# A two-layer graph kernel on one core: the merge and node products as plain float32 matmuls

## The chip, the core and the metric

The kernel runs on one core of a Trainium2 chip. The metric is the device time in microseconds (us) of one execution. A profiled execution gives the trace that is read here; its span, from the first to the last instruction, is a little shorter than the device time.

Engines are named as the profile names them: PE is the matmul engine (PEld its weight loads), DVE the vector engine, ACT the scalar engine, POOL GpSimd, SP the engine that issues the large loads.

## What is computed

There are 4096 nodes with 128 features. `adj` is a dense 4096 x 4096 matrix in float32.

```python
h = relu(layernorm(x))
out1 = mlp(2 * (adj @ h),  W1, b1)      # three layers, relu after each; 2 stands for 2 + eps
out2 = mlp(2 * (adj @ x2), W2, b2)
x = x + concat(out1, out2) @ Wm.T + bm              # "merge"
h = relu(layernorm(x))
node = h @ L1_W1                                    # 16 coefficients a node
y = einsum(node, einsum(h, L1_W2))                  # "pair": 16 products of 128 features, weighed and summed
x = x + relu(adj @ y + node @ b)
```

`node @ b` is `h @ (L1_W1 @ b)`, so the kernel takes both `node` and `node @ b` from one product with a matrix of 128 + 16 = 144 columns, called `aux`.

## The kernel before

**Split products.** Most operands are held as two tensors in the reduced float format `F32R`: a `hi` part, which ACT writes as a rounded copy, and a `lo` part, which DVE or POOL writes as the difference. A product is then three matmuls into the same accumulator: hi x hi, hi x lo, lo x hi (`exact`, lines 827 to 829; the layers of the two small networks write the three out by hand, lines 869, 870, 872).

**First pass.** `adj` is read in 8 blocks of 512 columns, and each block in 16 chunks of 256 rows. For every chunk SP loads 512 KB, ACT writes `adj_hi` (L438), DVE writes `adj_lo` (L608), and PE multiplies the chunk with `h` and with `x2`: 2 x 2 x 3 matmuls of 512 columns, into banks 0 and 1. A ring of 4 chunks lies between ACT and DVE on one side and PE on the other. The work on the nodes of block b ("node work") is put between the chunks of block b+1 by a written table, `FIRST_PASS`: the three layers after chunks 1, 2 and 3, `merge` after chunk 5, `turn` (four transposes) after 8, `aux` after 10, and the 16 `pair` banks from 11 on. ACT and DVE do their share three chunks later in their own order (`LAG` = 3), since they run ahead of PE by up to that much. This loop runs seven times (node work of blocks 0 to 6).

**The node work in steps.** ACT takes an accumulator twice: into `act_f32` (L453) and into `act_hi` (L454). DVE subtracts, `act_lo` (L664). This is done for both branches at the start and after each of the three layers. `merge` (L881 to L885) then needs all three tensors, and runs 4 tiles x 2 branches x 3 = 24 matmuls of 128 columns. DVE adds x (L671, `add_residual`) and normalises (L655), PE transposes (L891), ACT writes `h2t_hi` with relu (L473), DVE writes `h2t_lo` (L683), and `aux` (L894 to L901) runs 4 x 3 = 12 matmuls of 144 columns once `h2t_lo` is there. ACT copies its results out (L483, L484). The 48 matmuls of `pair` follow; DVE weighs each of the 16 banks (L694), and POOL sums them to `y` (L397 to L405).

**Second pass.** It multiplies each chunk of `adj` with `y` alone: 2 x 3 matmuls a chunk. Its opening runs blocks 0 and 1 over chunks 0 to 13 first, while the node work of block 7 goes on between them (table `SECOND_PASS`: merge after chunk 8, turn after 12, aux after 14, pair from 15), and then waits for the last pieces of `y`.

**Names in the profile.** It drops buffer numbers, so `act_f` is `act_f32`, `x_new` is `x0_new`, `x_hi` is `x2_hi`. `y_hi` and `y_lo` are the same memory as `h_hi` and `h_lo`, so the second pass shows `h_hi` and `h_lo` too.

Of the kernel before, what the change touches and what calls it, by code (L numbers as in the profile page):

```python
# [6 lines left out]
F32 = mybir.dt.float32  # L22
# [29 lines left out]

def two_layer_graph_kernel(nc, x, adj_t, x2, square_w, small_w, basis_w, row_w, pair_w, out):
# [10 lines left out]
    MERGE = BRANCHES * LAYERS * D  # L64
    SUM_STEPS = QUARTERS + 1


# [9 lines left out]

# [12 lines left out]

# [10 lines left out]
    with ExitStack() as ctx:  # L101
# [6 lines left out]

# [9 lines left out]
        aux_hi = sb("aux_hi", [P, AUX], F32R)  # L118
        aux_lo = sb("aux_lo", [P, AUX], F32R)
# [11 lines left out]
        h2t_lo = sb("h2t_lo", [P, BLOCK], F32R)  # L131
        node = sb("node", [P, TILES, K])
# [7 lines left out]
        with ExitStack() as first_pass:  # L140
            x2_hi = sb("x2_hi", [P, NODE_TILES, D], F32R, first_pass)
            x2_lo = sb("x2_lo", [P, NODE_TILES, D], F32R, first_pass)
            square_hi = sb("square_hi", [P, MERGE + BRANCHES * D], F32R, first_pass)
            square_lo = sb("square_lo", [P, MERGE + BRANCHES * D], F32R, first_pass)
# [21 lines left out]
        x2_raw = prod[:].rearrange("p q k f -> p q (k f)")  # L166

# [14 lines left out]
        square_in = sem("square_in")  # L182
        small_in = sem("small_in")
# [17 lines left out]
        aux_hi_ready = sem("aux_hi_ready")  # L201
        aux_lo_ready = sem("aux_lo_ready")
# [12 lines left out]
        h2t_lo_ready = sem("h2t_lo_ready")  # L215
        aux_done = sem("aux_done")
# [126 lines left out]
        def _(pool):  # L343
# [12 lines left out]
            for g in range(BLOCKS):  # L356
# [4 lines left out]
                if g == 0:  # L361

                    pool.dma_start(act_f32[:].rearrange("p b n -> p (b n)"), square_w).then_inc(square_in, 16)
# [66 lines left out]
        def _(sc):  # L430
# [20 lines left out]
            def take_act(source, br, func, **affine):  # L451
# [40 lines left out]

# [25 lines left out]
            def square_hi_part():  # L518
                sc.wait_ge(square_in, 16)
                nc.scalar.activation(square_hi[:], act_f32[:].rearrange("p b n -> p (b n)"),  # L520
                                     ACT.Copy).then_inc(square_hi_ready, 1)

            def aux_hi_part():
                sc.wait_ge(small_in, 16)
                nc.scalar.activation(aux_hi[:, D:AUX], small[:, 0:K], ACT.Copy).then_inc(aux_hi_ready, 1)
                sc.wait_ge(w1b_done, 1)
                nc.scalar.activation(aux_hi[:, 0:D], bank[2][:, 0:D], ACT.Copy).then_inc(aux_hi_ready, 1)

# [12 lines left out]
                         (12, square_hi_part), (13, lambda: h_hi_part(7)), (14, aux_hi_part)])  # L541
# [26 lines left out]

# [33 lines left out]
        def _(ve):  # L602
# [56 lines left out]
            def act_lo_part(b, n):  # L659

                for br in range(BRANCHES):
                    ve.wait_ge(act_f32_ready[br], b * (LAYERS + 1) + n + 1)
                    ve.wait_ge(act_hi_ready[br], b * (LAYERS + 1) + n + 1)
# [40 lines left out]

# [38 lines left out]
            def square_lo_part():  # L743
                ve.wait_ge(square_hi_ready, 1)
                nc.vector.tensor_tensor(square_lo[:], act_f32[:].rearrange("p b n -> p (b n)"),
                                        square_hi[:].bitcast(F32), ALU.subtract).then_inc(square_lo_ready, 1)

            def aux_lo_part():
                ve.wait_ge(aux_hi_ready, 2)
                nc.vector.tensor_tensor(aux_lo[:, D:AUX], small[:, 0:K], aux_hi[:, D:AUX].bitcast(F32), ALU.subtract)  # L750
                nc.vector.tensor_tensor(aux_lo[:, 0:D], bank[2][:, 0:D], aux_hi[:, 0:D].bitcast(F32),
                                        ALU.subtract).then_inc(aux_lo_ready, 1)

# [10 lines left out]
                         (12, square_lo_part), (13, lambda: h_lo_part(7)), (15, aux_lo_part)])  # L764
# [59 lines left out]
        def _(pe):  # L824
# [14 lines left out]
            def first_pass_chunk(blk, c, before=None):  # L839

                pe.wait_ge(lo_ready, blk * CHUNKS + c + 1)
                if c == 0 and before is not None:
                    pe.wait_ge(act_hi_ready[0], before * (LAYERS + 1) + 1)
# [3 lines left out]
                if c == 0 and before is not None:  # L847
                    pe.wait_ge(act_hi_ready[1], before * (LAYERS + 1) + 1)
# [15 lines left out]
            def mlp_layer(b, layer):  # L864
                for br in range(BRANCHES):
                    w = slice((br * LAYERS + layer) * D, (br * LAYERS + layer + 1) * D)

                    pe.wait_ge(act_hi_ready[br], b * (LAYERS + 1) + layer + 1)
                    nc.tensor.matmul(mlp_acc[br][:], square_hi[:, w], act_hi[:, br, :], start=True, stop=False)  # L869
                    nc.tensor.matmul(mlp_acc[br][:], square_lo[:, w], act_hi[:, br, :], start=False, stop=False)  # L870
                    pe.wait_ge(act_lo_ready[br], b * (LAYERS + 1) + layer + 1)
# [154 lines left out]
```

## Time and profile before

| | us |
|---|---|
| device time, median of 3 runs | 750.79 |
| lowest, highest | 750.55, 751.87 |
| span of the profiled execution | 749.4 |
| median less that span | 1.4 |
| PE busy | 706.0 (94%) |
| DVE busy | 557.1 (74%) |
| ACT busy | 383.6 (51%) |
| POOL busy | 255.6 (34%) |

A matmul's duration in a row is its way through the array, and the next one starts before it has ended; what one costs is the distance between two starts. One line of the program that multiplies in plain float32 shows as two weight loads and two matmuls. The loop of seven blocks begins at about 71 us of the span and takes 65.6 us each time; the node work of block 7 lies at about 531 to 605 us.

### The profile page before, as it was taken

How to read it: one execution, taken by the hardware profiler on the slowest of the kernel's cores; microseconds unless marked ns; L12 is line 12 of the kernel's file. 1: busy time of each engine (PE TensorE's matmuls, PEld its weight loads, DVE VectorE, ACT ScalarE, POOL GpSimd, SP SyncE). 2: the span in 40 equal slices, each digit the busy share in tenths (PEclk: the TensorE clock that was granted, in tenths of full speed). 3: DMA queues.
4: the chain of work that ended last, by engine and by line, in shares of the span. 5: the costliest groups of instructions: out<-in, count | busy, mean ns of one | idle time of the engine just before them, and what ended most of it. 6: DMA issues, size and time to landing. Idle time of an engine off the chain costs nothing.

```text
span 749.4 us, 10808 instructions
## 1 busy us (share of the span) xinstructions
PE 706.0 (94%) x3186; PEld 572.8 (76%) x3186; DVE 557.1 (74%) x736; ACT 383.6 (51%) x493; POOL 255.6 (34%) x213
## 2 busy tenths in 40 slices
PE   3987999999999999999999999999789889999997
PEld 2766888788778878877887887788578668888885
DVE  6899565865666586566658656665999789999996
ACT  5746632543363254336325433632575457777774
POOL 3265007503900750390075039007635920000000
PEclk9999999999999999999999999999999999999999
DMA  9928452545154254515425451583489689999960
GB/s 294 357 89 327 153 167 79 164 137 174 56 174 168 78 163 142 171 56 178 162 79 163 141 172 56 173 300 115 169 272 364 210 294 409 403 381 391 380 260 28
DMA packets 53523, 150.81 MB, mean 201 GB/s; under 512 B 5072, under 2 KB 17392, under 8 KB 53376
## 3 DMA queue, kind: packets, MB, share of 16 engines
q1 hardware_dynamic: 51984, 145.77, 55.8%
q0 software_dynamic: 1520, 4.81, 1.7%
q8 instruction: 8, 0.13, 0.1%
q14 instruction: 11, 0.09, 0.0%
HBM read 144.27 MB, written 6.29 MB: 201 GB/s over the span
## 4 chain that ended last, share of the span: by engine, by line
PE 76%; DVE 13%; issue 4%; ACT 3%; POOL 3%; DMA 1%; DVEq 0%; POOLq 0%; SPq 0%; ACTq 0%
PE bank L827 24%; PE bank L829 24%; PE bank L828 23%; DVE adj_lo L608 6%; DVE normed L655 2%; POOL psums L401 2%; PE bank L872 2%; ACT adj_hi L438 1%; DVE act_lo L664 1%; PE bank L869 1%; PE bank L870 1%; DMA adj_raw<-adj_t 1%; POOL psums L397 1%; ACT normed L510 1%; DVE prod L694 1%
## 5 line engine op out<-in xcount | busy, mean ns | idle before, releaser
L608 DVE TENSOR_TENSOR adj_lo<-adj_raw,adj_hi 128x1024 fp32r<-128x1024 f32 x208 | 283.8, 1388 | 46.2 <-ACT adj_hi L438 41.8
L438 ACT ACTIVATE adj_hi<-adj_raw 128x1024 fp32r<-128x1024 f32 x160 | 169.1, 1061 | 171.3 <-PE bank L829 164.4
L827 PE MATMUL bank<-adj_hi,h_hi 128*128 128x512 f32 x512 | 205.2, 401 | 10.9 <-DVE adj_lo L608 6.5
L829 PE MATMUL bank<-adj_hi,h_lo 128*128 128x512 f32 x512 | 202.0, 394 | 0.0
L828 PE MATMUL bank<-adj_lo,h_hi 128*128 128x512 f32 x512 | 201.4, 393 | 0.0
L694 DVE TENSOR_TENSOR prod<-bank,node 128x512 f32<-128x512 f32 x128 | 85.0, 689 | 63.8 <-PE bank L829 60.2
L827 PEld LDWEIGHTS bank<-adj_hi,h_hi 128*128 128x128 f32 x512 | 97.1, 190 | 37.5 <-DVE h_lo L784 5.7
L827 PE MATMUL bank<-adj_hi,x_hi 128*128 128x512 f32 x256 | 102.9, 402 | 19.2 <-POOL x_lo L359 11.6
L829 PEld LDWEIGHTS bank<-adj_hi,h_lo 128*128 128x128 f32 x512 | 96.8, 189 | 21.4
L828 PEld LDWEIGHTS bank<-adj_lo,h_hi 128*128 128x128 f32 x512 | 97.2, 190 | 19.6
L401 POOL TENSOR_TENSOR psums<-psums,prod 128x512 f32<-128x512 f32 x64 | 103.6, 1619 | 5.5
L829 PE MATMUL bank<-adj_hi,x_lo 128*128 128x512 f32 x256 | 103.0, 402 | 0.0
L828 PE MATMUL bank<-adj_lo,x_hi 128*128 128x512 f32 x256 | 102.4, 400 | 0.0
L388 POOL DMA_DIRECT2D x_kept<-x_new x8 | 4.5, 560 | 266.5 <-ACT node L484 266.5
L827 PEld LDWEIGHTS bank<-adj_hi,x_hi 128*128 128x128 f32 x256 | 48.8, 191 | 31.7 <-issue 11.5
L664 DVE TENSOR_TENSOR act_lo<-act_f,act_hi 128x512 fp32r<-128x512 f32 x64 | 47.2, 751 | 26.4 <-ACT act_hi L454 26.4
L608 DVE TENSOR_TENSOR adj_lo<-more_raw,adj_hi 128x1024 fp32r<-128x1024 f32 x48 | 58.8, 1226 | 6.3
L444 ACT ACTIVATE adj_hi<-more_raw 128x1024 fp32r<-128x1024 f32 x48 | 51.1, 1064 | 14.2 <-PE bank L829 14.2
L828 PEld LDWEIGHTS bank<-adj_lo,x_hi 128*128 128x128 f32 x256 | 48.9, 191 | 11.8
L829 PEld LDWEIGHTS bank<-adj_hi,x_lo 128*128 128x128 f32 x256 | 48.9, 191 | 11.6
L444 ACT ACTIVATE adj_hi<-adj_raw 128x1024 fp32r<-128x1024 f32 x48 | 50.0, 1060 | 12.7 <-PE bank L829 12.7
L397 POOL TENSOR_TENSOR psums<-prod 128x512 f32<-128x512 f32 x32 | 44.0, 1373 | 24.5 <-DVE prod L694 22.4
(98 smaller groups left out, 793.5 us busy)
## 6 DMA issues: line engine op xcount, KB each, us to landing
adj_raw<-adj_t SPq DMA_DIRECT2D x208, 512.0 KB, 4.2
more_raw<-adj_t SPq DMA_DIRECT2D x48, 512.0 KB, 6.0
y<-x SPq DMA_DIRECT2D x8, 256.0 KB, 8.0
prod<-x SPq DMA_DIRECT2D x8, 256.0 KB, 9.1
x_kept<-x_new POOLq DMA_DIRECT2D x8, 256.0 KB, 2.3
node_b_kept<-node_b_new POOLq DMA_DIRECT2D x8, 256.0 KB, 3.0
x<-x_kept SPq DMA_DIRECT2D x8, 256.0 KB, 3.9
node_b<-node_b_kept SPq DMA_DIRECT2D x8, 256.0 KB, 5.0
```

What stands on the lines that cost most here:

```text
L397: nc.gpsimd.tensor_tensor(psums[:], prod[:, 0], prod[:, 1], ALU.add).then_inc(sum_step, 1)
L401: nc.gpsimd.tensor_tensor(psums[:], psums[:], prod[:, q], ALU.add).then_inc(sum_step, 1)
L438: nc.scalar.activation(adj_hi[:, c % RING, :], adj_raw[:, c % RAW_RING, :], ACT.Copy).then_inc(hi_ready, 1)
L444: nc.scalar.activation(adj_hi[:, c % RING, :], long_ring(c), ACT.Copy).then_inc(hi_ready, 1)
L608: nc.vector.tensor_tensor(adj_lo[:, c % RING, :], adj_raw[:, c % RAW_RING, :] if raw is None else raw, adj_hi[:, c % RING, :].bitcast(F32) ...
L655: done = nc.vector.tensor_scalar(normed[:, j, :], rows[:, tiles.start + j, :], mean[:, col], rstd[:, col], ALU.subtract, ALU.mult)
L664: nc.vector.tensor_tensor(act_lo[:, br, :], act_f32[:, br, :], act_hi[:, br, :].bitcast(F32), ALU.subtract).then_inc(act_lo_ready[br], 1)
L694: nc.vector.tensor_tensor(prod[:, q], pair_acc[q][:].rearrange("p (k f) -> p k f", k=QK), coef, ALU.mult).then_inc(prod_done, 1)
L827: nc.tensor.matmul(acc, hi, right_hi, start=start, stop=False)
L828: nc.tensor.matmul(acc, hi, right_lo, start=False, stop=False)
L829: return nc.tensor.matmul(acc, lo, right_hi, start=False, stop=stop)
L872: nc.tensor.matmul(mlp_acc[br][:], square_hi[:, w], act_lo[:, br, :], start=False, stop=True).then_inc(mlp_done[br], 1)
```

## The change

- `merge` takes `act_f32` as it is and the merge weights `wm` in float32: one plain float32 matmul instead of three split ones, 8 in a block for 24.
- `aux` likewise takes a float32 `h2t_f32` and `aux_w`: 4 for 12. ACT writes `h2t_f32` ahead of `h2t_hi`. DVE takes `h2t_lo` from `h2t_f32` instead of from PSUM. `pair` still uses the split `h2t`, and now holds the wait for `h2t_lo` that `aux` had.
- After the third layer, ACT writes `act_f32` only and DVE makes no `act_lo`: two ACT and two DVE instructions fewer a block. The counts that `act_hi_ready` and `act_lo_ready` are compared with change to match.
- At the start, `square_w` has 768 columns instead of 1024 and `merge_w` comes by a DMA of its own on POOL's queue (one more issue); the splitting of the aux weights goes.

```diff
-                nc.scalar.activation(act_hi[:, br, :], source, func, **affine).then_inc(act_hi_ready[br], 1)
+                if split:
+                    nc.scalar.activation(act_hi[:, br, :], source, func, **affine).then_inc(act_hi_ready[br], 1)
...
-                    take_act(mlp_acc[br][:], br, ACT.Relu, bias=small[:, at:at + 1])
+                    take_act(mlp_acc[br][:], br, ACT.Relu, split=layer < LAYERS - 1, bias=small[:, at:at + 1])
...
+                nc.scalar.activation(h2t_f32[:], turned[:], ACT.Relu).then_inc(h2t_f32_ready, 1)
                 nc.scalar.activation(h2t_hi[:], turned[:], ACT.Relu).then_inc(h2t_hi_ready, 1)
...
+                ve.wait_ge(h2t_f32_ready, b + 1)
                 ve.wait_ge(h2t_hi_ready, b + 1)
-                nc.vector.scalar_tensor_tensor(h2t_lo[:], turned[:], 0.0, h2t_hi[:].bitcast(F32), ALU.max,
-                                               ALU.subtract).then_inc(h2t_lo_ready, 1)
+                nc.vector.tensor_tensor(h2t_lo[:], h2t_f32[:], h2t_hi[:].bitcast(F32),
+                                        ALU.subtract).then_inc(h2t_lo_ready, 1)
...
-                            + [(LAG + at["mlp"][n], lambda n=n: act_lo_part(b, n + 1)) for n in range(LAYERS)]
+                            + [(LAG + at["mlp"][n], lambda n=n: act_lo_part(b, n + 1)) for n in range(LAYERS - 1)]
...
-                    pe.wait_ge(act_lo_ready[br], (b + 1) * (LAYERS + 1))
+                    pe.wait_ge(act_f32_ready[br], (b + 1) * (LAYERS + 1))
...
-                        w = slice(MERGE + br * D, MERGE + (br + 1) * D)
-                        done = exact(merged[:, cols], act_hi[:, br, cols], act_lo[:, br, cols], square_hi[:, w],
-                                     square_lo[:, w], start=(br == 0), stop=(br == BRANCHES - 1))
+                        done = nc.tensor.matmul(merged[:, cols], act_f32[:, br, cols], wm[:, br * D:(br + 1) * D],
+                                                start=(br == 0), stop=(br == BRANCHES - 1))
...
-                pe.wait_ge(h2t_lo_ready, b + 1)
+                pe.wait_ge(h2t_f32_ready, b + 1)
...
-                    done = exact(mlp_acc[j // 2][:, at:at + AUX], h2t_hi[:, cols], h2t_lo[:, cols], aux_hi[:],
-                                 aux_lo[:], start=True, stop=True)
+                    done = nc.tensor.matmul(mlp_acc[j // 2][:, at:at + AUX], h2t_f32[:, j * P:(j + 1) * P], aux_w[:],
+                                            start=True, stop=True)
...
+                if n == 0:
+                    pe.wait_ge(h2t_lo_ready, b + 1)
...
-                pool.dma_start(act_f32[:].rearrange("p b n -> p (b n)"), square_w).then_inc(square_in, 16)
+                pool.dma_start(square_raw, square_w).then_inc(square_in, 16)
+                pool.dma_start(wm, merge_w).then_inc(merge_in, 16)
```

Line numbers shift: L827 to L829 become L797 to L799, the merge's matmul is L853 and that of `aux` L867.

On PE, at `merge` in the block loop, before (the first of eight such triples; x2 and h are the operands of the chunk around it, bank4 is `merged`):

```order
L829 MATMUL bank1<-adj_hi,x2_lo 128x512
L877 REGISTER_ALU
L879 ISA [waits act1_lo_ready,act0_lo_ready]
L827 MATMUL bank4<-square_hi,act_hi 128x128 [waits prod_done]
L828 MATMUL bank4<-square_lo,act_hi 128x128
L829 MATMUL bank4<-square_hi,act_lo 128x128
```

and now, up to the chunk that follows:

```order
L799 MATMUL bank1<-adj_hi,x2_lo 128x512
L847 REGISTER_ALU
L849 ISA [waits act1_f32_ready,act0_f32_ready]
L853 MATMUL bank4<-wm,act_f32 128x128 [waits prod_done]
L853 MATMUL bank4<-wm,act_f32 128x128 x7
L811 REGISTER_ALU
L797 MATMUL bank0<-adj_hi,h_hi 128x512 [waits lo_ready]
```

The merge keeps its place; its wait is now for ACT's `act_f32` alone.

On ACT, from the third layer's evacuation in the block loop, before:

```order
L453 ACTIVATE act_f32<-bank2,small 128x512 [waits mlp0_done]
L454 ACTIVATE act_hi<-bank2,small 128x512
L453 ACTIVATE act_f32<-bank3,small 128x512 [waits mlp1_done]
L454 ACTIVATE act_hi<-bank3,small 128x512
L437 REGISTER_ALU [waits raw_full7]
L438 ACTIVATE adj_hi<-adj_raw 128x1024 [waits chunk_used]
```

and now:

```order
L433 ACTIVATE act_f32<-bank2,small 128x512 [waits mlp0_done]
L433 ACTIVATE act_f32<-bank3,small 128x512 [waits mlp1_done]
L418 REGISTER_ALU [waits raw_full7]
L419 ACTIVATE adj_hi<-adj_raw 128x1024 [waits chunk_used]
L415 ISA
```

The second `act_f32` and the `adj_hi` behind it move up by the activations that go.

## Rows read from the trace of the kernel before

**Rows 1.** The page: busy us of each engine, share of the span, instructions.

```profile
PE 706.0 (94%) x3186; PEld 572.8 (76%) x3186; DVE 557.1 (74%) x736; ACT 383.6 (51%) x493; POOL 255.6 (34%) x213
```

**Rows 2.** Stretches: length, busy PE, PEld, DVE, ACT, POOL, PEclk, DMA share, GB/s.

```profile
60.90:64.20 3.30, 3.30 (x9) 2.57 (x8) 3.30 (x2) 1.81 (x3) 3.30 (x3) 0.50 1.02 415
71.40:137.00 65.60, 65.24 (x303) 53.45 (x302) 40.82 (x60) 29.01 (x40) 21.47 (x20) 1.00 0.41 133
137.00:202.60 65.60, 64.58 (x299) 52.69 (x298) 43.83 (x62) 27.76 (x38) 25.59 (x23) 1.00 0.42 136
612.00:740.00 128.00, 127.71 (x575) 105.61 (x574) 118.46 (x105) 99.05 (x97) 0.00 (x0) 1.00 0.89 339
```

**Rows 3.** Timeline of PE at merge: start us, us, engine line op, [idle before].

```profile
91.07 0.40 PE L829 MATMUL bank<-adj_hi,x_lo 128*128 128x512 f32 x1
91.31 0.22 PE L827 MATMUL bank<-square_hi,act_hi 128*128 128x128 f32 x1
91.37 0.27 PE L828 MATMUL bank<-square_lo,act_hi 128*128 128x128 f32 x1
...
93.82 0.27 PE L829 MATMUL bank<-square_hi,act_lo 128*128 128x128 f32 x1
93.93 0.44 PE L827 MATMUL bank<-adj_hi,h_hi 128*128 128x512 f32 x1
```

**Rows 4.** Timeline of PE at aux in the same block.

```profile
108.38 0.28 PE L828 MATMUL bank<-aux_lo,h2t_hi 128*128 128x144 f32 x1
...
109.50 0.27 PE L829 MATMUL bank<-aux_hi,h2t_lo 128*128 128x144 f32 x1
```

**Rows 5.** The one plain float32 matmul, L930: duration ns min/median/max, starts.

```profile
L930 PEld LDWEIGHTS bank<-basis x2: 181/182/184, 33.4 to 33.6; 16*128 16x128 f32 x2
L930 PE MATMUL bank<-basis x2: 270/321/372, 33.4 to 33.7; 16*128 16x128 f32 x2
```

**Rows 6.** Timeline of PE: that matmul, and the four float32 transposes of one block.

```profile
33.45 0.48 PE L930 MATMUL bank<-basis 16*128 16x128 f32 x2
...
102.33 0.60 PE L891 MATMUL bank<-ident,normed 128*128 128x128 f32 x4
```

**Rows 7.** Timeline of block 7 ahead of its merge.

```profile
548.92 0.72 ACT L453 ACTIVATE act_f<-bank,small 128x512 f32<-128x512 f32 x1
...
549.49 0.73 ACT L454 ACTIVATE act_hi<-bank,small 128x512 fp32r<-128x512 f32 x1
...
550.06 0.74 ACT L453 ACTIVATE act_f<-bank,small 128x512 f32<-128x512 f32 x1
...
550.32 1.97 DVE L664 TENSOR_TENSOR act_lo<-act_f,act_hi 128x512 fp32r<-128x512 f32 x2 [0.33 <-ACT act_hi L454]
...
550.75 0.39 PE L829 MATMUL bank<-adj_hi,h_lo 128*128 128x512 f32 x1
...
552.39 0.30 PE L827 MATMUL bank<-square_hi,act_hi 128*128 128x128 f32 x1 [1.25 <-DVE act_lo L664]
```

**Rows 8.** Timeline of block 7 from its residual to its transposes.

```profile
555.29 0.69 DVE L671 TENSOR_TENSOR x_new<-bank,y 128x512 f32<-128x512 f32 x1 [0.58 <-PE bank L829]
...
562.24 0.66 PE L891 MATMUL bank<-ident,normed 128*128 128x128 f32 x4 [1.42 <-DVE normed L655]
```

**Rows 9.** Timeline of block 7's sums on POOL, first and last, and PE behind them.

```profile
570.97 2.20 POOL L397 TENSOR_TENSOR psums<-prod 128x512 f32<-128x512 f32 x1 [1.81 <-DVE prod L694]
...
602.61 1.32 POOL L405 TENSOR_TENSOR y<-psums 128x128 f32<-128x128 f32 x1
...
604.89 0.51 PE L827 MATMUL bank<-adj_hi,h_hi 128*128 128x512 f32 x1 [0.49 <-DVE h_lo L784]
```

**Rows 10.** Timeline of the start: POOL, then the end of block 0.

```profile
15.30 1.80 POOL L359 TENSOR_TENSOR x_lo<-prod,x_hi 128x512 fp32r<-128x512 f32 x1 [1.57 <-ACT x_hi L499]
...
56.78 1.21 DVE L745 TENSOR_TENSOR square_lo<-act_f,square_hi 128x1024 fp32r<-128x1024 f32 x1
...
60.26 0.50 PE L827 MATMUL bank<-adj_hi,x_hi 128*128 128x512 f32 x1 [4.07 <-DVE adj_lo L608]
```

More of the change, by code:

```diff
@@ L50, in plan, with two_layer_graph_kernel @@
     return by_chunk
-def two_layer_graph_kernel(nc, x, adj_t, x2, square_w, small_w, basis_w, row_w, pair_w, out):
+def two_layer_graph_kernel(nc, x, adj_t, x2, square_w, merge_w, small_w, basis_w, row_w, pair_w, out):
     N = x.shape[0]
@@ L63, in two_layer_graph_kernel @@
     PAIRS = BLOCKS // 2
-    MERGE = BRANCHES * LAYERS * D
+    SQUARE = BRANCHES * LAYERS * D
     SUM_STEPS = QUARTERS + 1
@@ L131, in two_layer_graph_kernel @@
         h2t_lo = sb("h2t_lo", [P, BLOCK], F32R)
+        h2t_f32 = sb("h2t_f32", [P, BLOCK])
         node = sb("node", [P, TILES, K])
@@ L142, in two_layer_graph_kernel @@
             x2_lo = sb("x2_lo", [P, NODE_TILES, D], F32R, first_pass)
-            square_hi = sb("square_hi", [P, MERGE + BRANCHES * D], F32R, first_pass)
-            square_lo = sb("square_lo", [P, MERGE + BRANCHES * D], F32R, first_pass)
+            square_hi = sb("square_hi", [P, SQUARE], F32R, first_pass)
+            square_lo = sb("square_lo", [P, SQUARE], F32R, first_pass)
+            wm = sb("wm", [P, 2, BRANCHES * D], F32, first_pass)[:, 0, :]
             act_hi = sb("act_hi", [P, BRANCHES, BLOCK], F32R, first_pass)
@@ L166, in two_layer_graph_kernel @@
         x2_raw = prod[:].rearrange("p q k f -> p q (k f)")
+        square_raw = act_f32[:].rearrange("p b n -> p (b n)")[:, 0:SQUARE]
         bank = [ctx.enter_context(nc.psum_tensor(f"bank{n}", [P, BLOCK], F32)) for n in range(8)]
@@ L182, in two_layer_graph_kernel @@
         square_in = sem("square_in")
+        merge_in = sem("merge_in")
         small_in = sem("small_in")
@@ L215, in two_layer_graph_kernel @@
         h2t_lo_ready = sem("h2t_lo_ready")
+        h2t_f32_ready = sem("h2t_f32_ready")
         aux_done = sem("aux_done")
@@ L449, in root, with take_act @@
                 nc.scalar.activation(std[:, tiles], var[:, tiles], ACT.Sqrt).then_inc(ln_root, 1)
-            def take_act(source, br, func, **affine):
+            def take_act(source, br, func, split=True, **affine):
                 nc.scalar.activation(act_f32[:, br, :], source, func, **affine).then_inc(act_f32_ready[br], 1)
-                nc.scalar.activation(act_hi[:, br, :], source, func, **affine).then_inc(act_hi_ready[br], 1)
+                if split:
+                    nc.scalar.activation(act_hi[:, br, :], source, func, **affine).then_inc(act_hi_ready[br], 1)
             def take_acc(b, br):
@@ L519, in square_hi_part, with aux_weights @@
                 sc.wait_ge(square_in, 16)
-                nc.scalar.activation(square_hi[:], act_f32[:].rearrange("p b n -> p (b n)"),
-                                     ACT.Copy).then_inc(square_hi_ready, 1)
-            def aux_hi_part():
+                nc.scalar.activation(square_hi[:], square_raw, ACT.Copy).then_inc(square_hi_ready, 1)
+            def aux_weights():
                 sc.wait_ge(small_in, 16)
-                nc.scalar.activation(aux_hi[:, D:AUX], small[:, 0:K], ACT.Copy).then_inc(aux_hi_ready, 1)
+                nc.scalar.activation(aux_w[:, D:AUX], small[:, 0:K], ACT.Copy)
                 sc.wait_ge(w1b_done, 1)
-                nc.scalar.activation(aux_hi[:, 0:D], bank[2][:, 0:D], ACT.Copy).then_inc(aux_hi_ready, 1)
+                nc.scalar.activation(aux_w[:, 0:D], bank[2][:, 0:D], ACT.Copy).then_inc(aux_w_ready, 1)
             work = plan([(0, lambda: root(0, batch_tiles(0))), (0, lambda: x2_hi_part(0)),
@@ L744, in square_lo_part @@
                 ve.wait_ge(square_hi_ready, 1)
[L745 to L752, printed above, removed]
+                nc.vector.tensor_tensor(square_lo[:], square_raw, square_hi[:].bitcast(F32),
+                                        ALU.subtract).then_inc(square_lo_ready, 1)
             work = plan([(0, lambda: x_scale(0)), (0, lambda: normalize_x(0)),
@@ L842, in first_pass_chunk @@
                 if c == 0 and before is not None:
-                    pe.wait_ge(act_hi_ready[0], before * (LAYERS + 1) + 1)
+                    pe.wait_ge(act_hi_ready[0], before * LAYERS + 1)
                 done = times_adj(acc_h, h_hi, h_lo, c, c % RING)
@@ L847, in first_pass_chunk @@
                 if c == 0 and before is not None:
-                    pe.wait_ge(act_hi_ready[1], before * (LAYERS + 1) + 1)
+                    pe.wait_ge(act_hi_ready[1], before * LAYERS + 1)
                 times_adj(acc_x2, x2_hi, x2_lo, c, c % RING).then_inc(chunk_used, 1)
@@ L866, in mlp_layer @@
                     w = slice((br * LAYERS + layer) * D, (br * LAYERS + layer + 1) * D)
-                    pe.wait_ge(act_hi_ready[br], b * (LAYERS + 1) + layer + 1)
+                    pe.wait_ge(act_hi_ready[br], b * LAYERS + layer + 1)
                     nc.tensor.matmul(mlp_acc[br][:], square_hi[:, w], act_hi[:, br, :], start=True, stop=False)
                     nc.tensor.matmul(mlp_acc[br][:], square_lo[:, w], act_hi[:, br, :], start=False, stop=False)
-                    pe.wait_ge(act_lo_ready[br], b * (LAYERS + 1) + layer + 1)
+                    pe.wait_ge(act_lo_ready[br], b * LAYERS + layer + 1)
                     nc.tensor.matmul(mlp_acc[br][:], square_hi[:, w], act_lo[:, br, :], start=False,
@@ L933, in _ @@
             pe.wait_ge(square_lo_ready, 1)
-            pe.wait_ge(aux_lo_ready, 1)
+            pe.wait_ge(merge_in, 16)
+            pe.wait_ge(aux_w_ready, 1)
             with pe.Fori(0, BLOCKS - 1) as b:
@@ L1006 @@
         "x2": plain(inputs["L0_gnn_x2"]),
-        "square_w": plain(np.concatenate([w1.transpose(2, 0, 1).reshape(D, -1), w2.transpose(2, 0, 1).reshape(D, -1),
-                                          wm[:, :D].T, wm[:, D:].T], axis=1)),
+        "square_w": plain(np.concatenate([w1.transpose(2, 0, 1).reshape(D, -1), w2.transpose(2, 0, 1).reshape(D, -1)],
+                                         axis=1)),
+        "merge_w": plain(np.concatenate([wm[:, :D].T, wm[:, D:].T], axis=1)),
         "small_w": plain(np.concatenate([node_w, np.asarray(inputs["L0_gnn_b1"]).T,
```

15 lines of the change are left out of this document (6 added, 9 removed).

## The prediction

> **What bounds the kernel now.** The page comes first: PE is busy 94% of the span, DVE 74%, the others less [rows 1]. A busy share alone proves little, so the stretches come next. In one turn of the block loop PE is busy 64.58 of 65.60 us, and in the steady second pass 127.71 of 128.00, while DVE has 22 us to spare a turn in the first and 10 us in the second [rows 2]. So PE sets the pace from 71 to 531 us and from 612 us on, and a microsecond of PE work taken out there shortens the run by as much. What a PE instruction costs is then read as the distance between two starts in the timeline, at merge [rows 3] and at aux [rows 4]. The exceptions are the start, where PE waits for DVE [rows 10], and block 7, where merge and turn wait for DVE and the last chunks for POOL's sums [rows 7 to 9]. There a shorter matmul gives nothing by itself; what counts is how early the chain arrives.
>
> **The split products.** Twenty-four merge matmuls run from 91.31 to 93.93: the second starts 0.06 behind the first, and from 91.37 to 93.82 there are 22 steps of 0.111 us [rows 3]. A matmul of 512 columns holds PE for 0.23 (from the last of the chunk, 91.07, to 91.31), so by its columns one of 128 would need 0.058. The step of 0.111 is therefore the weight load's, one for each matmul. In aux, of 144 columns, ten steps from 108.38 to 109.50 give 0.112 [rows 4]. Cost a block: merge 24 x 0.111 = 2.67, aux 12 x 0.112 = 1.34.
>
> **The plain products.** The kernel has one plain float32 matmul, L930, of 128 columns: one line, two weight loads and two matmuls [rows 5]. Each of these pairs I call a pass. So merge becomes 16 passes and aux 8. What is a pass worth? The two together last 0.48 from 33.45, to 33.93 [rows 6]. The durations are 372 and 270 ns [rows 5]; the first ends at 33.82, the second, 270 long, starts at 33.66 and ends at 33.93. Start to start that is 0.21, end to end 0.11. The first start stands before its weights are in the array (its load starts at the same 33.4 and the second load 0.11 later), so the ends are the truer measure. Two more rows agree: 270 is 0.05 more than the 0.22 of the first merge matmul, which waited for nothing [rows 3], so 128 columns take about 0.058 + 0.05 = 0.11 in plain float32, the same as a weight load; and the four float32 transposes, 0.60 long together, step by (0.60 - 0.27) / 3 = 0.11 [rows 6], with the 0.27 of rows 5 for the last one's own way. A pass thus costs the greater of its load, 0.111, and its columns, about 0.107 for 128 and 0.107 x 144/128 = 0.12 for 144. Merge: 16 x 0.111 = 1.78, a gain of 0.89. Aux: 8 x 0.122 = 0.98, a gain of 0.36. Bounds: if the load hides fully, merge is 16 x 0.107 = 1.71 (0.07 better); if load and columns add up, a pass costs 0.21 and 0.23 (second rival). I take the hidden load, since the distance of the ends and of the transposes both say so.
>
> A rule speaks against the change. The Trainium skill, "FP8 and Floating Point Precision", section "TensorE Precision Notes", has true float32 as four passes through the array (high and low part of either operand, every combination), where the split product has three. At the same price for each, merge would go from 24 to 32 of 0.111, 3.55, and aux from 1.34 to 1.79; the sum would be +10.6 over eight blocks instead of -10. The rows do not bear out the same price: 0.11 for each recorded half of L930 is the time of two runs over 128 columns at 0.058, so the four are there, but with two weight loads in place of three, and here the load is what is paid for.
>
> **The block loop, seven turns.** Gain 0.89 + 0.36 = 1.25 each, 8.75 in all. That ACT and DVE lose two instructions each of about 0.7 us after the third layer is worth nothing here: in the loop PE does not wait at merge (91.07 to 91.31 is the usual step [rows 3]), and DVE has room [rows 2]. The added `h2t_f32` on ACT, about 0.7 us by its other evacuations [rows 7], delays `h2t_hi`, `h2t_lo` and the `adj_hi` queued behind it by that much. ACT's load of 27.76 us in 65.60 [rows 2] and three chunks of lead cover it; without that lead it would cost up to 0.7 a turn, 4.9 in all, which I leave as a bound. The wait for `h2t_lo` now stands ahead of the first pair bank, three chunks of 2.8 us behind turn, and is long over.
>
> **Block 7.** Merge waits 1.41 there: PE is through with chunk 8 at 550.75 + 0.23 = 550.98 and starts merge at 552.39, when `act_lo` is done [rows 7]. Now it needs only the second `act_f32`. That ended at 550.80, and comes about 0.57 earlier since the `act_hi` ahead of it, 549.49 to 550.06 by starts, is gone. So the wait goes whole, and merge ends 1.41 + 0.89 = 2.3 earlier, near 552.9. What is late next is DVE: `add_residual` began at 555.29, 0.58 after DVE was free [rows 8]. DVE is also freed of 1.97 of `act_lo` [rows 7], but its two `adj_lo` ahead of the residual have to follow ACT's `adj_hi`, which move up by the two activations of 0.57, 1.1 only; I put the residual at 553.5, 1.8 earlier. Turn follows that chain and not PE, which waited 1.42 there [rows 8] and will wait about 2: gain 1.8. Aux then gives 0.36, and ACT's longer evacuation of turn takes nothing, as aux waits for the first of the two. From there the chain node, weighing, POOL's sums (570.97 to 603.9 nearly without a gap), last piece of y, PE at 604.89 [rows 9] moves as one. Block 7: 1.8 + 0.36 = 2.1. Bounds: 0, if the chain hangs on work that does not move, and 2.3 + 0.36 = 2.7.
>
> **The start.** `square_lo` shrinks from 1024 to 768 columns: 1.21 becomes about 0.9. It stands on DVE ahead of the `adj_lo` that PE awaits at 60.26 [rows 10]: gain 0.3. The aux weights' own subtraction stands behind that; I take no gain for it. The extra DMA issue comes on POOL ahead of the second x2 piece, before which POOL stood idle for 1.57 [rows 10]: nothing, as long as an issue is shorter than that.
>
> **Sum.** 749.4 - 8.75 - 2.1 - 0.3 = 738.2 for the span; the median lies 1.4 over the span, so 739.6.
>
> **Rivals.**
> Passes whose load is not hidden. Each costs 0.107 + 0.107 = 0.21 at 128 columns and 0.23 at 144. For it: the starts of the two L930 matmuls are 0.21 apart [rows 5]. Against it: their ends, and the transposes. Merge would be 3.4 (+0.73), aux 1.82 (+0.48): seven turns +8.5. In block 7 the wait saved outweighs the longer merge (-1.41 + 0.73), and aux takes 0.48: about -0.2; the start -0.3. Time 749.4 + 8.0 + 1.4 = 758.8. The loop begins to lose where a pass costs more than 4.01 / 24 = 0.167. The Trainium skill's four passes for three come out at nearly the same time, and have their chance here.
>
> Block 7's chain does not move. POOL's sums and DVE's order would be the bound whatever PE does; the gains of loop and start remain: 741.7. For it: PE waits three times there. Against it: every wait of rows 7 and 8 leads back to a step that moves.
>
> The clock. From 60.9 to 64.2, soon after PE had stood still for four microseconds, the granted clock was 0.50 [rows 2], that is 1.2 of 2.4 GHz; eight matmuls at 0.43 instead of 0.23 cost 1.6. The idle time before it gets 0.3 shorter, turn's in block 7 0.5 longer. One stretch fewer gives 738.0, one more 741.2.
>
> That a float32 line isn't taken as plain float32 is excluded by L930 [rows 5].
>
> **Chances.** The forecast with the clock as before 0.60, a clock stretch more or fewer 0.15, block 7's chain stuck 0.10 (with half of its gain gone rather than all, mostly), passes at 0.21, or a price between, 0.10, other losses from ACT's added work 0.05. The best case is 739.6 less 0.5 for fully hidden loads and less 1.6 for the clock, 737.5; to the other side 741.7 plus 1.6 is 743.3. Range 737.3 to 743.5; outside it lies mainly the slow pass. A measurement of this kernel tells 0.2% (1.5 us) from no change. Faster takes all cases but the slow pass and a part of the last: 0.91; within 0.2%, a pass near 0.17: 0.02; slower 0.07.
>
> **What the profile after would show.** Merge: two records for each of eight matmuls, 16 steps of 0.11 from its first matmul to the chunk behind it, and 8 of 0.12 at aux; a turn of the loop at 64.35 instead of 65.60. In block 7 no wait ahead of merge, about 2 ahead of turn, POOL's first sum 2.1 earlier than the loop's gain accounts for. In the second pass nothing but the shift. It would be wrong if passes step by over 0.13, if a turn of the loop shortens by less than its matmuls (a new wait for `adj_lo` behind ACT's added work), or if the waits for `y` at the end of block 7 grow by what turn gained.

## The result and the profile after

| | before | changed |
|---|---|---|
| median, us | 751.18 (4 runs) | 740.59 (4 runs) |
| lowest, highest | 750.55, 751.87 | 740.34, 741.12 |
| span of the profiled execution | 749.4 | 739.4 |
| a turn of the block loop | 65.60 | 64.44 |

The ratio is 0.9856, with a 95% interval of 0.9841 to 0.9872. The forecast was 739.6, in a range of 737.3 to 743.5; 10.6 us are gone where 11.2 were forecast (of the median of that time, 750.79).

The page of the changed kernel, busy us, against [rows 1]:

```profile
PE 697.1 (94%) x3090; PEld 563.0 (76%) x3090; DVE 544.5 (74%) x718; ACT 378.8 (51%) x485; POOL 256.5 (35%) x214
```

PE has 96 matmuls fewer. That is 8 x (24 - 16) + 8 x (12 - 8): the 8 merge matmuls of a block are 16 records and the 4 of aux 8, as L930 was two.

Two stretches of the changed kernel, columns as in [rows 2]: a turn of the loop, and the steady second pass.

```profile
134.30:198.74 64.44, 63.55 (x286) 51.45 (x287) 42.38 (x60) 27.16 (x38) 25.59 (x23) 1.00 0.42 138
602.00:730.00 128.00, 127.67 (x575) 105.65 (x574) 118.48 (x105) 99.28 (x97) 0.00 (x0) 1.00 0.89 340
```

The second pass is as it was. In the loop PE is idle for 0.89 us a turn, so PE is still the bound; most of that is one wait for DVE, to which an experiment below comes.

Timeline of PE at the first merge and the first aux:

```profile
91.50 0.40 PE L799 MATMUL bank<-adj_hi,x_lo 128*128 128x512 f32 x1
91.73 1.95 PE L853 MATMUL bank<-wm,act_f 128*128 128x128 f32 x16
93.44 0.48 PE L797 MATMUL bank<-adj_hi,h_hi 128*128 128x512 f32 x1
93.75 0.39 PE L798 MATMUL bank<-adj_lo,h_hi 128*128 128x512 f32 x1
...
107.89 1.14 PE L867 MATMUL bank<-aux_w,h2t_f 128*128 128x144 f32 x8
108.78 0.49 PE L797 MATMUL bank<-adj_hi,h_hi 128*128 128x512 f32 x1
```

Sixteen records last 1.95 in all, the last of them 0.275 by itself, so the steps are (1.95 - 0.275) / 15 = 0.112. Eight of 144 columns give (1.14 - 0.286) / 7 = 0.122. These are the two values that the prediction took. From the start of the matmul ahead to the second one behind, merge takes 3.14 in the trace before and 2.25 now, aux 1.80 and 1.44: gains of 0.89 and 0.36.

Block 7 of the changed kernel, the rows that answer to [rows 7] and [rows 8]:

```profile
541.23 1.30 ACT L433 ACTIVATE act_f<-bank,small 128x512 f32<-128x512 f32 x2
...
543.14 0.40 PE L799 MATMUL bank<-adj_hi,h_lo 128*128 128x512 f32 x1
543.37 1.95 PE L853 MATMUL bank<-wm,act_f 128*128 128x128 f32 x16
543.51 2.36 DVE L585 TENSOR_TENSOR adj_lo<-adj_raw,adj_hi 128x1024 fp32r<-128x1024 f32 x2 [1.20 <-ACT adj_hi L419]
...
545.79 0.68 DVE L648 TENSOR_TENSOR x_new<-bank,y 128x512 f32<-128x512 f32 x1
...
549.68 0.47 PE L797 MATMUL bank<-adj_hi,h_hi 128*128 128x512 f32 x1 [0.27 <-DVE adj_lo L585]
...
552.73 0.66 PE L860 MATMUL bank<-ident,normed 128*128 128x128 f32 x4 [1.44 <-DVE normed L632]
...
561.13 2.19 POOL L378 TENSOR_TENSOR psums<-prod 128x512 f32<-128x512 f32 x1 [1.82 <-DVE prod L672]
```

The second `act_f32` ends at 542.53, before PE comes to merge, and merge follows its chunk at the usual 0.23: the wait of 1.41 is gone. The residual starts right when DVE has done its two `adj_lo`, not when merge is done. Turn waits for DVE as before, 1.44 idle. POOL's first sum stands 32.18 behind the first layer of block 7 (528.95), where it stood 34.36 behind it: 2.2 earlier than the loop's gain accounts for, and 2.1 was forecast.

To add up the difference I cut both traces at five points: the first matmul of PE, the first layer's first matmul in block 0 and in block 7, and turn of block 7, and the transposes of the second output at the end of the opening.

| stretch | before | changed | difference | forecast |
|---|---|---|---|---|
| up to PE's first matmul | 11.57 | 12.30 | +0.73 | 0 |
| to the first layer of block 0 | 64.49 | 64.15 | -0.34 | -0.3 |
| seven turns, to the first layer of block 7 | 460.55 | 452.50 | -8.05 | -8.75 |
| to turn of block 7 | 25.63 | 23.77 | -1.86 | -1.8 |
| to the end of the opening | 50.21 | 49.76 | -0.45 | -0.36 |

The lines add up to 9.97 of the 10.0 between the two spans. The first line is most likely scatter of the start: in the profiles of the twelve kernels below, several of which start with the same instructions, PE's first matmul stands anywhere from 10.94 to 11.98, and 12.30 is later than in any of them.

### The profile page after: what moved, and what is told of

It reads as the page before. It is cut to its first block, busy times and chain, and to the rows that moved or that the text cites. A ratio compares the mean times of both kernels' runs of the same rounds, so it can differ in the third digit from the quotient of the medians.

```text
span 739.4 us, 10583 instructions
## 1 busy us (share of the span) xinstructions
PE 697.1 (94%) x3090; PEld 563.0 (76%) x3090; DVE 544.5 (74%) x718; ACT 378.8 (51%) x485; POOL 256.5 (35%) x214
## 4 chain that ended last, share of the span: by engine, by line
PE 75%; DVE 13%; issue 4%; ACT 3%; POOL 3%; DMA 1%; DVEq 0%; POOLq 0%; SPq 0%; ACTq 0%
PE bank L797 23%; PE bank L799 22%; PE bank L798 22%; DVE adj_lo L585 7%; DVE normed L632 2%; PE bank L853 2%; POOL psums L382 2%; PE bank L842 2%; ACT adj_hi L419 1%; PE bank L839 1%; PE bank L840 1%; PE bank L867 1%; DVE act_lo L641 1%; DMA adj_raw<-adj_t 1%; POOL psums L378 1%
## 5 line engine op out<-in xcount | busy, mean ns | idle before, releaser
L797 PE MATMUL bank<-adj_hi,h_hi 128*128 128x512 f32 x512 | 206.4, 403 | 10.7 <-DVE adj_lo L585 6.4
L799 PE MATMUL bank<-adj_hi,h_lo 128*128 128x512 f32 x512 | 201.6, 394 | 0.0
L797 PEld LDWEIGHTS bank<-adj_hi,h_hi 128*128 128x128 f32 x512 | 97.0, 190 | 37.1 <-DVE h_lo L754 5.6
L797 PE MATMUL bank<-adj_hi,x_hi 128*128 128x512 f32 x256 | 103.6, 405 | 19.7 <-POOL x_lo L339 12.3
L799 PEld LDWEIGHTS bank<-adj_hi,h_lo 128*128 128x128 f32 x512 | 96.8, 189 | 21.8
L799 PE MATMUL bank<-adj_hi,x_lo 128*128 128x512 f32 x256 | 102.8, 402 | 0.0
L797 PEld LDWEIGHTS bank<-adj_hi,x_hi 128*128 128x128 f32 x256 | 48.9, 191 | 32.6 <-issue 12.3
L799 PEld LDWEIGHTS bank<-adj_hi,x_lo 128*128 128x128 f32 x256 | 48.8, 191 | 12.2
L433 ACT ACTIVATE act_f<-bank,small 128x512 f32<-128x512 f32 x48 | 33.0, 691 | 37.3 <-PE bank L842 37.3
```

The lines of the kernel that those rows point to most:

```text
L797: nc.tensor.matmul(acc, hi, right_hi, start=start, stop=False)
L799: return nc.tensor.matmul(acc, lo, right_hi, start=False, stop=stop)
```

## The experiments

A "turn" is the distance of the first layer's first matmuls of two blocks, from the profile of each kernel. Where one figure is given it is that of the five turns in the middle; of the seven in the table above the first is shorter (64.66 before) and the last, which runs into block 7 with its own order, longer (67.87). A ratio is to the kernel before, run again beside each group of experiments, with medians of 751.53, 750.69 and 750.81.

**Each half alone.** The first kernel keeps the float32 merge and takes aux back to split products:

```diff
-                    done = nc.tensor.matmul(mlp_acc[j // 2][:, at:at + AUX], h2t_f32[:, j * P:(j + 1) * P], aux_w[:],
-                                            start=True, stop=True)
+                    done = exact(mlp_acc[j // 2][:, at:at + AUX], h2t_hi[:, cols], h2t_lo[:, cols], aux_hi[:],
+                                 aux_lo[:], start=True, stop=True)
```

> Merge in plain float32 (and the third layer's split gone), aux in split products as before. Theory A (a pass, that is one recorded weight load and matmul of a plain float32 line, costs the greater of its load, 0.111, and its columns; the parts add up): aux gives back 0.36 in each of eight blocks, 2.9, so 740.6 + 2.9 = 743.5; a turn of the block loop 0.36 longer than in the changed kernel. Rival B (what paid was the relief of ACT and DVE after the third layer and not the matmuls of aux): within 0.5 of 740.6.

Measured: 742.48 (741.32 to 742.97), ratio 0.9875 with 0.9857 to 0.9893; a turn 64.70, 0.90 under the kernel before.

The second is the kernel before with the same lines the other way round.

> Aux in plain float32, merge and the third layer's split as before. Theory A: 8 x 0.36 = 2.9 less than the kernel before, 748.3, with a turn of the loop at about 65.25; ACT's added h2t_f32 (0.6 us a block) costs nothing. Rival B: the added evacuation on ACT sits ahead of adj_hi and takes back up to 0.6 in each turn, 751 to 752.

Measured: 749.29 (748.79 to 750.29), ratio 0.9972 with 0.9959 to 0.9984; a turn 65.29, 0.31 under the kernel before. Theory B falls on both sides: aux has its own gain, and ACT's added evacuation doesn't cancel it. The merge's turn is as worked out, 0.89. That of aux is not: its own rows give 0.36 and the turn 0.31, and of the 2.9 expected of aux in the total about 2 came in either run (742.48 for an expected 743.5, 749.29 for 748.3). Of the seven turns' loss against the forecast this is the first trace.

**The third layer's split.** ACT and DVE do it as before, though no product reads it (turn waits for it, when it has long been there):

```diff
-                    take_act(mlp_acc[br][:], br, ACT.Relu, split=layer < LAYERS - 1, bias=small[:, at:at + 1])
+                    take_act(mlp_acc[br][:], br, ACT.Relu, bias=small[:, at:at + 1])
...
-                            + [(LAG + at["mlp"][n], lambda n=n: act_lo_part(b, n + 1)) for n in range(LAYERS - 1)]
+                            + [(LAG + at["mlp"][n], lambda n=n: act_lo_part(b, n + 1)) for n in range(LAYERS)]
```

> The changed kernel, but ACT still writes act_hi and DVE act_lo after the third layer; nothing reads them, merge waits for act_f32 alone, turn waits for act_lo (long there). Theory A: the seven turns of the loop as in the changed kernel; in block 7 merge still doesn't wait, but DVE's residual comes about 1.3 later, since two act_lo stand ahead of adj_lo on DVE and two act_hi on ACT; turn and all behind it follow: 740.6 + 1.3 = 741.9. Rival C (in block 7 only the wait ahead of merge counted): 740.6. Rival B (the relief counts in each turn too): each turn longer by 0.2 or more, 743 or more.

Measured: 741.62 (741.23 to 741.97), ratio 0.9868; a turn 64.41 to 64.47, block 7 from its first layer to turn 25.05 instead of 23.77. So dropping four instructions is worth nothing in the loop and 1.28 in block 7, although merge waits in neither kernel. What counted in block 7 is DVE's order. The rows of this kernel:

```profile
541.57 1.96 DVE L641 TENSOR_TENSOR act_lo<-act_f,act_hi 128x512 fp32r<-128x512 f32 x2 [0.34 <-ACT act_hi L435]
...
542.29 1.95 PE L853 MATMUL bank<-wm,act_f 128*128 128x128 f32 x16
...
543.60 2.36 DVE L585 TENSOR_TENSOR adj_lo<-adj_raw,adj_hi 128x1024 fp32r<-128x1024 f32 x2
545.88 0.68 DVE L648 TENSOR_TENSOR x_new<-bank,y 128x512 f32<-128x512 f32 x1
```

Merge starts at 542.29 and is long over when DVE, held up by `act_lo` and the two `adj_lo` behind it, comes to the residual at 545.88. Set against the changed kernel, both counted from the first layer of block 7 (527.85 here, 528.95 there), merge starts at the same time, 14.44 and 14.42, and the residual 1.19 later, 18.03 and 16.84.

**The price of a pass, by itself.** Merge done twice:

```diff
-                for j in range(TILES):
+                for j in list(range(TILES)) * 2:
```

> The changed kernel with the eight merge matmuls done twice over, the second time overwriting the same results. It measures a pass by itself. Theory A: 16 more passes of 0.112, 1.79 in each of seven turns (12.5), and 1.2 in block 7, where DVE has 0.6 to spare: 754.3. Rival D (a pass costs 0.21, load and columns one after the other): 3.4 a turn, 764 or more.

Measured: 754.36 (753.47 to 754.97); a turn 66.21, 1.77 above the changed kernel, for 16 passes: 0.111 each. So load and columns of a pass do not add up: at 0.107 each they would give 0.21, which is excluded. Block 7 grew by 1.36 and not by 1.79.

**Where 0.09 a turn went.** Cutting the turns finer showed that the stretch of the pair banks, whose instructions are the same, is 19.31 in the kernel before and in the one with the merge alone, and 19.40 in each kernel with the edit of aux. (It runs from the first pair matmul to the first matmul behind the last: 48 of pair and 36 of the chunks between them.) In the changed kernel `h2t_f32` is one tensor more, and all behind it lie 1472 bytes further on; the tensors between `aux_w` and it, `h2t_hi` and `h2t_lo` among them, lie 576 bytes earlier, as `aux_w` is one tensor for two. Two runs tell addresses from work. The kernel before, with a tensor that nobody uses:

```diff
+        pad = sb("pad", [P, 368])
         node = sb("node", [P, TILES, K])
```

> The kernel before with an unused tensor of 368 float32 columns after h2t_lo, so that everything behind it (node, prod, x2, square, act, pair) lies 1472 bytes further on, as in the changed kernel; no instruction differs. In the traces so far the stretch of the pair banks is 0.09 longer in a turn with each kernel that has aux's edit, and unchanged with the merge's edit alone. Theory E (the addresses do it): a turn of the loop 65.68 to 65.72 instead of 65.60, the 0.09 in the pair stretch. Rival F (h2t_f32's extra evacuation, or DVE's h2t_lo reading SBUF, does it): 65.60 as before. In the total either is under 1 us.

And the changed kernel with `h2t_f32` behind all others and `aux_w` as large as the two it replaced:

```diff
-        aux_w = sb("aux_w", [P, AUX])
+        aux_w = sb("aux_w", [P, 2, AUX])[:, 0, :]
...
-        h2t_f32 = sb("h2t_f32", [P, BLOCK])
...
+            h2t_f32 = sb("h2t_f32", [P, BLOCK], F32, first_pass)
```

> The changed kernel with its tensors at the addresses of the kernel before (aux_w padded to the two it replaces, h2t_f32 behind all others). Theory E: a turn of the loop at about 64.35 instead of 64.44, total about 740.0. Rival F: 64.44 and 740.6.

Measured: 751.02 (749.30 to 751.80) and a turn of 65.63 to 65.68 for the first; 739.27 (737.63 to 740.43) and 64.31 to 64.35 for the second. The totals scatter too much to show a microsecond; the turns of one profile agree with each other to 0.05 and show it. PE's timeline, the first pair matmul of the third turn and the first behind the last. Before:

```profile
243.67 0.39 PE L827 MATMUL bank<-pair_hi,h2t_hi 128*128 128x512 f32 x1
...
262.98 0.39 PE L827 MATMUL bank<-adj_hi,h_hi 128*128 128x512 f32 x1
```

Before with the unused tensor:

```profile
244.19 0.39 PE L828 MATMUL bank<-pair_hi,h2t_hi 128*128 128x512 f32 x1
...
263.68 0.40 PE L828 MATMUL bank<-adj_hi,h_hi 128*128 128x512 f32 x1
```

Changed, at the old addresses:

```profile
239.30 0.39 PE L797 MATMUL bank<-pair_hi,h2t_hi 128*128 128x512 f32 x1
...
258.62 0.39 PE L797 MATMUL bank<-adj_hi,h_hi 128*128 128x512 f32 x1
```

That is 19.31, 19.49 and 19.32. The unused tensor alone makes it longer, by more even than in the changed kernel, and the old addresses make it as short as before. The other kernels bear it out: the seven with the old addresses have 19.31 to 19.32 in every turn, the five with those of the changed kernel 19.40 to 19.41. Theory E stands and F falls; the size in the first of the two was 0.18 and not 0.09, of which the chunks behind gave back most, so that the turn grew by 0.03 to 0.08 only. Why an address matters to these matmuls was not tried.

**Where plain float32 stops paying.** Pair's products have 512 columns. One matmul for three there:

```diff
-                exact(pair_acc[q][:], h2t_hi[:, cols], h2t_lo[:, cols], pair_hi[:, part], pair_lo[:, part],
-                      start=True, stop=True).then_inc(pair_done, 1)
+                nc.tensor.matmul(pair_acc[q][:], h2t_f32[:, cols], pair_hi[:, part], start=True,
+                                 stop=True).then_inc(pair_done, 1)
```

> The changed kernel with pair's products in plain float32 too: one matmul of 512 columns (two passes) for three split ones; h2t_hi, h2t_lo and pair_lo are still made, but not used. Theory A: at 512 columns the columns are paid for and not the load, so a pass costs 1024 / 2.4 = 427 ns and two 0.853 against 3 x 0.2285 = 0.686: 16 banks are 2.7 a turn, 21 over eight blocks, if nothing waits for them: 761 to 762, a turn at 67.1. Rival G (plain float32 is cheaper than three split products at any width, as at 128 and 144): below 740.

Measured: 752.20 (750.08 to 753.26), 11.6 above the changed kernel; a turn 66.19, up by 1.75. The passes of this kernel, on PE:

```profile
115.03 3.60 PE L879 MATMUL bank<-pair_hi,h2t_f 128*128 128x512 f32 x8
```

They step by (3.60 - 0.59) / 7 = 0.43, where 0.59 is the last one's own duration. The price was right, and rival G falls: at this width plain float32 loses. The total was not, 11.6 of the 21. Of 2.6 a turn in matmuls (four banks take 3.66 instead of 3.00) 0.9 came back, since the first layer's wait for `act_lo` (next experiment) is gone from all turns; that the longer pair stretch gives DVE and POOL the time for it is likely, and no run shows it by itself. In block 7 the dearer matmuls cost nothing, 49.48 from turn to the end of the opening against 49.76: POOL's sums set the pace there. Up to the first layer of block 0 it is 1.5 shorter, and why is open.

**A wait that was there all along.** In the changed kernel, as in the one before, the first layer waits on its third matmul in each turn but the first: the step to it is 1.01 to 1.03 (1.05 before) instead of 0.23. PE of the changed kernel:

```profile
139.99 0.40 PE L839 MATMUL bank<-act_hi,square_hi 128*128 128x512 f32 x1
140.23 0.39 PE L840 MATMUL bank<-act_hi,square_lo 128*128 128x512 f32 x1
141.24 0.50 PE L842 MATMUL bank<-act_lo,square_hi 128*128 128x512 f32 x1 [0.62 <-DVE act_lo L641]
```

and DVE of the kernel before, at the same place:

```profile
132.68 8.40 DVE L608 TENSOR_TENSOR adj_lo<-adj_raw,adj_hi 128x1024 fp32r<-128x1024 f32 x4
141.00 1.55 DVE L664 TENSOR_TENSOR act_lo<-act_f,act_hi 128x512 fp32r<-128x512 f32 x2
```

Four `adj_lo` take 2.1 each here, where they take 1.39 on average, with POOL's sums beside them. In block 0, which has no sums beside it, the `adj_lo` ahead of `act_lo` takes 1.22 and PE does not wait. That the sums are the cause is read from this; no run takes them away. Merge no longer needs `act_lo`, so the three layers can go one chunk later with merge left in place:

```diff
-FIRST_PASS = {"mlp": (1, 2, 3), "merge": 5, "turn": 8, "aux": 10, "pair": lambda n: 11 + n // 4}
+FIRST_PASS = {"mlp": (2, 3, 4), "merge": 5, "turn": 8, "aux": 10, "pair": lambda n: 11 + n // 4}
```

> The changed kernel with the three layers after chunks 2, 3, 4 instead of 1, 2, 3 in the block loop; merge stays after chunk 5, since it now waits only for act_f32. In the changed kernel the first layer's third matmul waits 0.8 a turn for act_lo, which DVE makes only after four adj_lo slowed by POOL's sums. Theory H: that wait goes and no other comes, 7 x 0.78 = 5.4 less: 735.2. Rival I (merge then waits, or the wait only moves into the adj chunks that DVE is late with): 740.

Measured: 735.17 (734.34 to 736.07), ratio 0.9793 with 0.9777 to 0.9809; a turn 63.50. The wait is gone and no other has come, as theory H has it. That the total came out to a tenth is luck: the turn lost 0.94 and not 0.78 (0.80 for the wait, 0.11 for the step behind it), but in the turns that had the wait only, and the table also moves the first layer of block 0 by a chunk. The same line in the kernel before:

> The kernel before with the block loop's layers after chunks 2, 3, 4 and nothing else. The wait for act_lo in the first layer, 0.8 a turn, goes here too. Theory H1 (act_lo after the third layer is ready 2.1 after it, a chunk takes 2.8, so merge doesn't wait): a turn at 64.8, 745.3. Rival H2 (the gain needs the change, since the split merge waits for act_lo): 0.7 or more of it is lost in each turn, 750.

Measured: 747.28 (746.44 to 748.72), ratio 0.9954; a turn 64.91. It saves 0.69 a turn there, and 0.94 in the changed kernel. PE of this kernel at merge:

```profile
156.44 0.32 PE L827 MATMUL bank<-square_hi,act_hi 128*128 128x128 f32 x1
```

It starts 0.44 after the matmul ahead (0.41 in most turns) instead of 0.23: the split merge does wait, and with the step behind it merge takes 3.42 instead of 3.14, where the plain one stays at 2.25. Neither of the two theories as put: most of the gain is to be had without the change, and about a quarter of it, 0.25 of 0.94 a turn, comes of it. In the totals it is 3.5 for the kernel before and 5.4 for the changed one.

**Block 7, three tables.** All three have the old addresses and the block loop's new table. First:

```diff
-SECOND_PASS = {"mlp": (2, 4, 6), "merge": 8, "turn": 12, "aux": 14, "pair": lambda n: 15 + n // 2}
+SECOND_PASS = {"mlp": (2, 4, 6), "merge": 7, "turn": 11, "aux": 13, "pair": lambda n: 14 + n // 2}
```

> The changed kernel with old addresses and the block loop's layers after chunks 2, 3, 4, and in block 7 merge, turn, aux and pair each one chunk earlier (after 7, 11, 13, from 14). PE waited 1.6 ahead of turn and about 5 at the end of block 7 for y, so what counts there is when the chain starts. Theory C (the chain from merge to y sets block 7's end, and starts earlier by the 1.1 that merge can): 735.2 - 0.7 for the addresses - 1.1 = 733.4. Rival (DVE's order, with adj_lo ahead of the residual, holds the chain): 734.5 or more.

Second, `"mlp": (3, 5, 7), "merge": 8` and the rest as it was:

> As the kernel with old addresses and layers after 2, 3, 4, but in block 7 the layers after chunks 3, 5, 7 instead of 2, 4, 6, merge and all behind as in the changed kernel. PE's wait of 1.9 in the first layer is filled with a chunk, and the chain from merge starts about 0.8 earlier, when act_f32 is there. 735.2 - 0.7 - 0.8 = 733.7. Rival (the layers come later by what the wait was, merge then waits and nothing is gained): 734.5.

Third, `"mlp": (2, 4, 5), "merge": 6, "turn": 10, "aux": 12`, pair from 13:

> As the first of these, with block 7's layers after chunks 2, 4, 5, merge after 6, turn after 10, aux after 12, pair from 13. The third layer then waits about 0.7 for the second's split, and merge about 0.5. If the chain from merge sets the end, it starts 1 to 2 earlier than with merge after 7: 732.3. Rival (ACT and DVE, three chunks ahead in their own order, can't take the layers so close): the same as or slower than with merge after 7, 733.5 to 735.

Measured: 734.08 (733.48 to 734.35), 733.55 (733.17 to 735.33) and 735.92 (734.91 to 736.28). Up to block 7 all three share the loop's table, and the old addresses give 1.0 over the kernel with that table alone, where 0.7 was put. In the first, turn comes 1.1 earlier after the first layer, 22.69 against 23.80, as worked out; then 0.5 is lost up to the end of the opening, 50.27 against 49.75. The last adding operations of POOL and the halving behind them (L384), in this kernel:

```profile
579.23 4.30 POOL L382 TENSOR_TENSOR psums<-psums,prod 128x512 f32<-128x512 f32 x2
583.61 0.79 POOL L384 TENSOR_TENSOR psums<-psums 128x256 f32<-128x256 f32 x1
```

and in the one with the loop's table alone:

```profile
580.92 3.49 POOL L382 TENSOR_TENSOR psums<-psums,prod 128x512 f32<-128x512 f32 x2
584.49 1.59 POOL L384 TENSOR_TENSOR psums<-psums 128x256 f32<-128x256 f32 x1
```

The adds take 0.8 more and the halving 0.8 less, and POOL's last piece of `y` is done 41.27 and 41.28 behind turn. So the sums are not where the 0.5 goes. It goes behind them: in the last chunks of the opening PE waits longer for `adj_lo`, first this kernel, then the one with the loop's table alone:

```profile
591.94 0.50 PE L797 MATMUL bank<-adj_hi,h_hi 128*128 128x512 f32 x1 [1.17 <-DVE adj_lo L585]
```

```profile
593.09 0.50 PE L797 MATMUL bank<-adj_hi,h_hi 128*128 128x512 f32 x1 [0.75 <-DVE adj_lo L585]
```

In the second, the first layer of block 7 starts 2.1 later and turn follows it 2.5 sooner (21.30 against 23.80): 0.4 of the 0.8 worked out, and nothing is lost behind (49.73).

The third gained nothing at turn over the first (22.61), whose wait grew to 2.27, and lost 3.3 behind it. Half of that is the clock. Right behind that wait the granted clock fell; the stretch, and two of PE's steps in it:

```profile
545.40:548.80 3.40, 3.40 (x10) 2.63 (x9) 3.40 (x5) 2.82 (x4) 0.00 (x0) 0.51 1.10 390
```

```profile
545.74 0.63 PE L797 MATMUL bank<-adj_hi,h_hi 128*128 128x512 f32 x1
546.16 0.63 PE L798 MATMUL bank<-adj_lo,h_hi 128*128 128x512 f32 x1
```

The steps are 0.42 to 0.43 instead of 0.23, in no other of the tables' profiles does the clock fall there, and aux comes 1.6 later after turn, as does POOL's last piece of `y` (42.88 against 41.27). The other 1.7 is lost behind the sums, as in the first. The total is what the rival said, slower than the first, but nothing shows that ACT and DVE could not take the layers so close, which was its reason; and whether the clock fell in the other four executions too is not known by stretch. The best version is the second or the first; their ratios, 0.9774 (0.9756 to 0.9791) and 0.9775 (0.9759 to 0.9790), can't be told apart. Both medians are 6.5 to 7 us under the changed kernel's.

## Why the prediction came out as it did

- **PE is the bound, a microsecond of PE is a microsecond of the run.** Right in the loop: merge's 0.89 came as 0.90 of the turn, and 16 passes added 1.77. It passed over the one wait for DVE that is in the turn, 0.8 at the first layer; that wait stayed as it was (1.05 to 1.03 for the step), so the microseconds counted in full, but a table could take it away.
- **A pass costs the greater of load and columns.** Right, and in size: 0.112 at 128 columns, 0.122 at 144, and at 512, where it had not been asked, 0.43. The two ends of the L930 matmuls were the measure, and the two starts would have misled.
- **The rule of four passes for three** (the Trainium skill, "FP8 and Floating Point Precision", section "TensorE Precision Notes"). The trace agrees with the four passes: 0.43 for each of two records of 512 columns is 1024 columns at 2.4 GHz, where a split matmul of 512 steps by 0.23. It decides where columns are paid for: 0.853 for plain against about 0.686 for split at 512 columns. At 128 the load is paid, two for three, and plain wins.
- **The loop: 1.25 a turn, 8.75 in all.** This step failed in size. The turn shortened by 1.16, the seven by 8.05. Of the missing 0.09 to 0.1 a turn the addresses are the cause: with the old ones it is 1.27. The prediction counted instructions and their waits, and put the place of the tensors at nothing without saying so. Its 739.6 came out as 740.59, and 0.7 of that 1.0 is this step.
- **ACT's added evacuation costs nothing, bound 4.9.** Right: the kernel with aux alone kept 0.31 of its 0.36 a turn, and what is missing is no more than the addresses' part.
- **The third split's removal is worth nothing in the loop.** Right, shown by the kernel that keeps it.
- **Block 7: merge's wait goes, DVE is late next, 1.8 at turn.** Right: 1.86, and 1.28 of it hangs on DVE and ACT being rid of the third split. Turn's wait was forecast at about 2; it stayed at 1.44 idle, since PE first had a new small one of 0.43 for `adj_lo` between 549.02 and 549.68. The chain behind turn gave 0.45 for 0.36.
- **The start: 0.3.** The stretch gave 0.34, and was outweighed in this profile by a first matmul that was 0.73 late.
- **The clock.** As the forecast had it, no stretch more or fewer. Before the end of the second pass the granted clock fell to 0.50 three times in either trace: at about 44, at about 61, and at 600 before and 590 now. The second of them in the changed kernel, against [rows 2]:

```profile
61.30:64.60 3.30, 3.30 (x9) 2.62 (x8) 3.30 (x2) 2.12 (x4) 3.30 (x3) 0.50 1.03 417
```

## What to carry to other kernels

Count a matmul as the greater of its weight load and its columns, and count records and not lines: three split matmuls of 128 columns pay three loads, 0.33 us, and a plain float32 one two, 0.22; at 512 columns the columns are paid for, 0.69 for the three and 0.86 for the plain one. When an operand is no longer needed, look where its consumers stood in the order: the wait that the order was written around may be gone. Here one entry of a table, the layers a chunk later, gave half as much again as the change (5.4 on top of 10.6); but try it on the kernel before as well, where it gave 3.5 of them. And when an edit adds a tensor, put it behind the others, or compare stretches whose instructions didn't change.

## What the runs showed of the hardware that was not expected

The place of tensors in SBUF changes the pace of matmuls that are otherwise the same: 19.31, 19.40 and 19.49 us for a stretch of 84 matmuls of 512 columns, repeated in all seven turns to 0.01, with the same instructions. A shift of 1472 bytes gave 0.18 in one kernel; in the other, where `h2t_hi` and `h2t_lo` lay 576 bytes earlier besides, the two together gave 0.09. The mechanism is open.
